# The upper plane of x1 moves from GpSimd to ScalarE, and five queues are reordered around it

## The diff under test

ScalarE's x1_to_planes takes the index of the plane, and ScalarE now makes both planes of x1: plane 0 behind the gating, plane 1 behind h_high. GpSimd's x1_upper_plane is no longer called in the loop (its call in the first slot stays). On ScalarE hidden chunk 5 goes ahead of modulate_x and h_high, and chunks 6 and 7 stay behind them, with x1's plane 1 between. On VectorE both halves of x are centred and scaled before the statistics of y, which stood between them. In SyncE's queue the read of m's rows goes ahead of y's transposing read, and the store of x1's planes stands behind the store of y's moments. The first two slots and the last ones get small reorderings of the same kind.

```diff
--- before.py
+++ after.py
@@ -439,14 +439,15 @@
                     planes_to_memory(s + A)
                 if live(s, B):
                     statistics_out("m", s + B)
-                if live(s, A):
-                    planes_to_tokens(s + A)
                 if live(s, B):
                     statistics_in("m", s + B)
+                if live(s, A):
+                    planes_to_tokens(s + A)
+                if live(s, A):
+                    statistics_out("y", s + A)
                 if live(s, O):
                     x1_to_memory(s + O)
                 if live(s, A):
-                    statistics_out("y", s + A)
                     statistics_in("y", s + A)
                 if live(s, E):
                     store(s + E, (p + E) % RING)
@@ -510,8 +511,8 @@
                 low(0, 6)
                 upper_plane(0)
                 x1_upper_plane(0)
+                inverse_std("y", 3)
                 inverse_std("x", 5)
-                inverse_std("y", 3)
 
             def slot(s, p):
                 if live(s, 0):
@@ -524,8 +525,6 @@
                 if live(s, 0):
                     for k in range(2, 4):
                         low(s, k)
-                if live(s, O):
-                    x1_upper_plane(s)
                 if live(s, 0):
                     low(s, 4)
                 if live(s, A):
@@ -696,10 +695,10 @@
                 wait(act, y_ready, s + A + 1)
                 nc.scalar.activation(plane(0), y_bits(0), ACT.Copy).then_inc(planes_ready, 1)
 
-            def x1_to_planes(s):
+            def x1_to_planes(s, j=0):
                 planes_free(act, "x1", s + O)
                 act.wait_ge(x1_ready, s + O + 1)
-                nc.scalar.activation(plane(0), x1_bits((s + O) % RING, 0), ACT.Copy).then_inc(x1_planes_ready, 1)
+                nc.scalar.activation(plane(j), x1_bits((s + O) % RING, j), ACT.Copy).then_inc(x1_planes_ready, 1)
 
             def first_slot():
                 hidden_relu(0, 0)
@@ -732,9 +731,11 @@
                         hidden(s, k)
                     affine_y(s - 1)
                     hidden_relu(s, 2)
-                    hidden_square(s, 2)
+                    hidden_relu(s, 3)
                     z_high(s)
-                    hidden_high(s, 2)
+                    for k in range(2, 4):
+                        hidden_square(s, k)
+                        hidden_high(s, k)
                 if ends(s):
                     hidden(s, 0)
                     hidden(s, 1, 2)
@@ -748,27 +749,37 @@
                 if live(s, 0) and s > 1:
                     hidden_relu(s, 0)
                     hidden_square(s, 0)
-                if live(s, O) and s > 1:
+                if live(s, A) and s > 1:
                     z_high(s)
                 if live(s, 0) and s > 1:
                     hidden_high(s, 0)
                     hidden(s, 1)
                     hidden(s, 2)
+                if live(s, O) and not live(s, A):
+                    z_high(s)
                 if live(s, A):
                     y_to_planes(s)
                 if live(s, 0):
-                    hidden(s, 3)
-                    hidden(s, 4)
+                    for k in range(4 if s == 1 else 3, 5):
+                        hidden(s, k)
                 if live(s, A):
                     gating(s)
-                if live(s, O):
+                if live(s, A):
                     x1_to_planes(s)
+                if live(s, 0):
+                    hidden(s, 5)
                 if live(s, X):
                     modulate_x(s, p)
                     h_high(s)
+                if live(s, A):
+                    x1_to_planes(s, 1)
                 if live(s, 0):
-                    for k in range(5, F):
-                        hidden(s, k)
+                    hidden(s, 6)
+                if live(s, O) and not live(s, A):
+                    x1_to_planes(s)
+                    x1_to_planes(s, 1)
+                if live(s, 0):
+                    hidden(s, 7)
                 if live(s, B):
                     modulate_m(s, p)
                     m_high(s, p)
@@ -1018,9 +1029,9 @@
                     spike_pass(s, 0)
                 if s == 1:
                     spike_pass(s, 1)
+                    scan(s, p)
                     spike_pass(s, 2)
                     normalise("y", s - 1, p)
-                    scan(s, p, [0])
                 if live(s, O):
                     gated(s)
                 if live(s, E) and s > 1:
@@ -1054,12 +1065,11 @@
                 if live(s, X):
                     centre("x", s, p, 0)
                     centre("x", s, p, 1)
-                if live(s, A):
-                    stats_of("y", s)
                 if live(s, X):
                     scale("x", s, 0)
                     scale("x", s, 1)
                 if live(s, A):
+                    stats_of("y", s)
                     stats_settled("y", s)
                     moments_of("y")
                 if live(s, S):
@@ -1114,10 +1124,10 @@
                 scale("x", 0, 0)
                 scale("x", 0, 1)
                 m_low(0, 0)
-                h_low(0)
                 stats_of("y", 0)
                 stats_settled("y", 0)
                 moments_of("y")
+                h_low(0)
                 stats_of("x", 0)
                 stats_settled("x", 0)
                 moments_of("x")
```

More of the change, by code:

```diff
@@ L441, in slot @@
                     statistics_out("m", s + B)
+                if live(s, B):
+                    statistics_in("m", s + B)
                 if live(s, A):
                     planes_to_tokens(s + A)
-                if live(s, B):
-                    statistics_in("m", s + B)
+                if live(s, A):
+                    statistics_out("y", s + A)
                 if live(s, O):
```

## The program it belongs to

```python
# x: 8 x 1024 x 256 (8192 tokens), float32; mod = silu(c) @ wmod gives sa, ca, ga, sb, cb, gb per batch
h = layernorm(x) * (1 + ca) + sa
q, v, g = h @ Wq.T, h @ Wv.T, h @ Wg.T
state = decay_scan(v, decay)              # along the tokens, state = decay * state + v
y = layernorm(q * state, ln_gamma, ln_beta) * silu(g)
x = x + ga * (y @ Wo.T)                   # x1 in the kernel
m = layernorm(x) * (1 + cb) + sb
hidden = square(relu(m @ W_fc.T))         # 256 -> 1024
drive = hidden @ W_proj.T                 # 1024 -> 256
out = x + gb * spikes(drive) / 5          # spikes: a count of five thresholds that drive passes
```

## Baseline

| what | value |
|---|---|
| median of 3 runs | 659.77 us (658.85 to 661.04) |
| the profiled execution | 653.26 us, span 651.5 us |
| TensorE matmul busy | 591.1 us (91%) |
| VectorE busy | 542.9 us (83%) |
| ScalarE busy | 421.7 us (65%) |
| GpSimd busy | 304.6 us (47%) |
| mean granted clock | 0.958 |

### One profiled run, no edit

The page is one execution under the profiler, slowest core; times in us unless marked ns, Lnnn a source line. Parts: engine busy times, 40 slices in busy tenths (PEclk is TensorE's granted clock), DMA queues, the critical chain, the costliest instruction groups (busy, mean ns, idle before and its releaser), DMA issues.

```text
span 651.5 us, 7235 instructions
## 1 busy us (share of the span) xinstructions
PE 591.1 (91%) x2465; PEld 467.7 (72%) x2465; DVE 542.9 (83%) x858; ACT 421.7 (65%) x577; POOL 304.6 (47%) x259
## 2 busy tenths in 40 slices
PE   8998998769899898989989898998979899979995
PEld 7776886558678686867868686886858678757774
DVE  5598875988979889799988989899987887786566
ACT  4336753675766668577766857767774776685751
POOL 2663553453537346263734635463562627262540
PEclk8989999779989898999989999999979989999998
DMA  9402252665483646646454554835463452621200
GB/s 351 180 22 95 66 193 71 198 172 143 129 227 79 149 152 161 172 131 167 148 149 152 154 171 129 225 106 126 160 173 118 130 130 51 176 80 50 66 32 32
DMA packets 91764, 88.21 MB, mean 135 GB/s; under 512 B 70096, under 2 KB 70096, under 8 KB 91472
## 3 DMA queue, kind: packets, MB, share of 16 engines
q1 hardware_dynamic: 91440, 86.96, 46.6%
q10 hardware_dynamic: 288, 0.79, 0.3%
HBM read 50.87 MB, written 22.72 MB: 113 GB/s over the span
## 4 chain that ended last, share of the span: by engine, by line
PE 44%; DVE 27%; ACT 12%; DMA 8%; issue 7%; POOL 1%; SPq 1%; DVEq 0%; ACTq 0%
PE drive L1233 18%; PE fc_ps L1195 12%; PE pair L1195 12%; DVE h L880 4%; DMA by_token<-y_planes 3%; DVE stats_y L859 3%; ACT hidden_f L623 3%; ACT h L681 3%; DMA y_planes<-by_token 2%; DVE spikes L916 2%; ACT hidden_f L630 2%; DVE stats_m L859 2%; DVE x L944 2%; ACT by_token L697 2%; DVE drive L916 1%
## 5 line engine op out<-in xcount | busy, mean ns | idle before, releaser
L487 POOL TENSOR_TENSOR sq_lo<-hidden_f,sq_hi 128x512 fp32r<-128x512 f32 x111 | 163.5, 1477 | 191.4 <-ACT sq_hi L634 190.2
L1195 PE MATMUL fc_ps<-m_hi,fc_hi 128*128 128x512 f32 x256 | 108.2, 423 | 46.9 <-ACT hidden_f L623 46.2
L623 ACT ACTIVATE hidden_f<-fc_ps 128x512 f32<-128x512 f32 x128 | 75.0, 586 | 79.8 <-PE fc_ps L1195 79.8
L1195 PE MATMUL fc_ps<-m_hi,fc_lo 128*128 128x512 f32 x256 | 105.4, 412 | 0.0
L1233 PE MATMUL drive<-sq_hi,proj_hi 128*128 128x512 f32 x256 | 104.3, 408 | 0.8 <-DVE x L933 0.8
L1233 PE MATMUL drive<-sq_hi,proj_lo 128*128 128x512 f32 x256 | 103.3, 403 | 0.0
L1233 PE MATMUL drive<-sq_lo,proj_hi 128*128 128x512 f32 x256 | 102.8, 402 | 0.0
L1195 PEld LDWEIGHTS fc_ps<-m_hi,fc_hi 128*128 128x128 f32 x256 | 50.1, 196 | 67.8 <-ACT hidden_f L623 56.5
L1195 PE MATMUL fc_ps<-m_lo,fc_hi 128*128 128x512 f32 x256 | 84.6, 413 | 0.0
L634 ACT ACTIVATE sq_hi<-hidden_f 128x512 fp32r<-128x512 f32 x128 | 80.6, 630 | 3.7 <-DVE hidden_f L989 0.2
L630 ACT ACTIVATE hidden_f<-hidden_f 128x512 f32<-128x512 f32 x124 | 78.3, 633 | 3.8
(11 more groups left out here) (129 smaller groups left out, 1080.0 us busy)
## 6 DMA issues: line engine op xcount, KB each, us to landing
xt<-x_tok SPq DMA_DIRECT2D x16, 512.0 KB, 6.0
xc<-x_ch SPq DMA_DIRECT2D x16, 512.0 KB, 7.3
rows_m<-stat_rows_m SPq DMA_DIRECT2D x15, 512.0 KB, 4.6
out_ch<-x SPq DMA_DIRECT2D x15, 512.0 KB, 5.3
h<-x_ch SPq DMA_DIRECT2D x14, 512.0 KB, 6.7
rows_x<-stat_rows_x SPq DMA_DIRECT2D x14, 512.0 KB, 5.1
x_planes<-by_token SPq DMA_DIRECT2D x14, 512.0 KB, 3.7
y_planes<-by_token SPq DMA_DIRECT2D x13, 512.0 KB, 2.8
```

The costliest lines, as they stand in the source:

```text
L487: nc.gpsimd.tensor_tensor(sq_lo[:, k, :], sq[:, k % SQ, :], sq_hi[:, k, :].bitcast(F32), ALU.subtract).then_inc(sq_lo_ready, 1)
L623: nc.scalar.activation(relu[:, k % RELU, :], half(fc_ps, k % 2), ACT.Relu).then_inc(relu_ready, 1)
L1195: last = nc.tensor.matmul(out, w[:, columns:columns + P], x, start=i == 0, stop=i == n - 1)
```

## Timing with the edit

The edit saved 4.4% of the run time.

The changed kernel takes 631.3 us (median of 4 runs, 629.35 to 633.55) against 660.4 us for the kernel before (median of 4 runs, 658.85 to 661.23). The ratio is 0.956, with a 95% interval from 0.9525 to 0.960: 29 us faster. Ratios in this text leave out one run of the kernel before, 665.51 us, which lay over 1.5% above its fastest. Its profiled execution took 633.55 us, span 631.8 us, at a mean granted clock of 0.986. The two profiled executions lie only 20 us apart, since the one of before (653.26 us) is 7 us faster than that kernel's median.

A forecast was written before the change was run, and what follows sets the result against it. TensorE has the most work and in steady slots stands still once for ScalarE; 659.8 - 34 (relu wait) + 10 (time given back) - 4 (clock) = 632 us, between 617 and 650 us; faster 0.88, within 0.3% 0.04, slower 0.08.

The forecast's parts named there:

- The main cause: TensorE's 2.84 us wait at hidden chunk 7 for chunk 5's relu goes in about 12 slots: 34 us off.
- the clock: Over the whole run, fewer pauses lift the mean granted clock a little from 0.958: 4 us off.
- The time given back: ScalarE's extra plane leaves TensorE waiting about 0.8 us at projections and m's high part in 12 slots: 10 us added.
- the rows of y: In the queue they come later, behind the store of x1's planes, but still before they are needed; no time counted.
- The copy and the centring: GpSimd's 2.05 us copy slows VectorE's two subtractions centring x to 3.99 us; moving it helps ready h some 3 us sooner.
- The slower case: h no sooner, ScalarE's chain to m's high part sets the slot: 2.06 us added, 1.39 saved, 668 us; slower given 0.08.

## Review

### Why the prediction was right in its total, and where it was wrong inside

**The main cause, as forecast.** The prediction said that TensorE stands still 2.84 us per slot because the relu of hidden chunk 5 stood behind modulate_x and h_high in ScalarE's list, and that the change takes this wait away, for 34 us in all. It was so: TensorE's waits for relus fell from 46.2 us to 6.8 us, and the kernel from 660.4 to 631.3 us. Moving chunk 5 ahead of modulate_x, and nothing else, took the old kernel from 656.9 to 617.8 us (ratio 0.939). ScalarE had room for it: its 2.30 us of idle before modulate_x took the 1.8 us of a chunk (three operations of about 0.6 us).

**The wait was sized about right, the clock too small.** With chunk 5's move alone the waits for relus fell by 34.5 us (46.2 to 11.7), which is the 34 us forecast for this term. New waits of 7.9 us came at the projections. TensorE's busy time for the same matmuls fell by 8.8 us, from 591.1 to 582.3 us. Together that is 35 us, against 34 us between the two profiled spans (651.5 and 617.5 us); the other 5 of the 39 us come in because the profiled run of the kernel before was faster than its median, and that of the kernel with the move slower. I had given the clock 4 us. What it costs shows in the timeline of the kernel before, in TensorE's rows after two of the waits:

```profile
330.71 0.80 PE L1195 MATMUL fc_ps<-m_hi,fc_hi 128*128 128x512 f32 x1 [2.84 <-ACT hidden_f L623]
331.31 0.63 PE L1195 MATMUL fc_ps<-m_hi,fc_lo 128*128 128x512 f32 x1
331.74 0.63 PE L1195 MATMUL fc_ps<-m_hi,fc_hi 128*128 128x512 f32 x1
...
334.00 0.40 PE L1233 MATMUL drive<-sq_lo,proj_hi 128*128 128x512 f32 x1
334.24 0.39 PE L1233 MATMUL drive<-sq_hi,proj_hi 128*128 128x512 f32 x1
...
368.87 0.51 PE L1195 MATMUL fc_ps<-m_hi,fc_hi 128*128 128x512 f32 x1 [2.84 <-ACT hidden_f L623]
369.21 0.39 PE L1195 MATMUL fc_ps<-m_hi,fc_lo 128*128 128x512 f32 x1
369.44 0.40 PE L1195 MATMUL fc_ps<-m_hi,fc_hi 128*128 128x512 f32 x1
```

After the first, matmuls start 0.43 us apart, and some 3 us later 0.24 us apart: the engine came out of the wait at the lower of its two clock levels (1.2 GHz) and rose to 2.4. After the second, also of 2.84 us, they start 0.23 us apart at once. Of the ten waits between 177 and 522 us seven were followed by slow matmuls and three were not (those that ended at 293.86, 368.87 and 443.93). Between 145 and 528 us the mean granted clock was 0.96; in the changed kernel between 142 and 506 us it was 1.00. The profiled run of the kernel before, at 0.958, was among its faster ones. Over the 14 runs of that kernel beside the experiments the mean granted clock lay between 0.943 and 0.961, and the time moved with it: 653.95 us at 0.961, 662.4 at 0.951. The changed kernel's runs had 0.986 to 0.992. The clock's part was not measured by itself.

**The time given back was forecast for the wrong reason and was too small.** I expected about 10 us back, because ScalarE's extra plane stands ahead of chunks 6 and 7. TensorE did get new waits of 22.5 us at the projections, but the plane is not their cause: with the plane back on GpSimd the changed kernel took 630.0 us, the same, and these waits stood at 21.9 us. The cause is a line of the change that the prediction did not speak of: the read of m's rows went ahead of y's transposing read in SyncE's queue. It waits there for m's moments to reach memory, so y's read goes out 4.76 us behind the store of y's planes. VectorE then idles 35.8 us in 12 waits for y's tokens, m is scaled late, and chunk 7's low part and m's high part end the slot. With only these two transfers put back in their old order the kernel took 605.6 us, VectorE's wait was 3.7 us, and the waits at the projections were 4.5 us. This order costs 24 to 26 us, so the change keeps 29 of the 53 to 55 us that its other parts bring.

The prediction also misread the queue in one point. It said that the rows of y come later than before, behind the store of x1's planes. In the kernel before, the moments of y and the read of its rows both stood behind that store; the change takes the moments ahead of it and leaves the read behind. No time hung on it: VectorE's waits for y's rows were 6.1 us before and 6.6 us after.

**The copy and the centring.** I took GpSimd's copy of x1's plane as what slows VectorE's centring of x (3.99 us for the pair of subtractions). The copy is over half of the slowing, 1.6 of 2.7 us, and a subtraction is the rest. Without the copy the pair takes 1.28 us. With the copy back in the changed kernel it takes 2.40 us, the copy being over by then and GpSimd's next subtraction, of chunk 4, running beside it. In the kernel before, the centring met both, the copy (to 361.52) and this subtraction; the first row below is the subtraction:

```profile
361.46 1.77 POOL L487 TENSOR_TENSOR sq_lo<-hidden_f,sq_hi 128x512 fp32r<-128x512 f32 x1
...
351.80 1.39 DVE L859 BATCH_NORM_STATS2 stats_m<-by_token 128x6 f32<-128x256 f32 x4
...
352.04 2.06 POOL L493 COPY by_token<-y 128x1024 uint16<-128x1024 uint16 x1 [2.13 <-DVE y L953]
```

The Trainium skill, SBUF — State Buffer, section SBUF: two separate sides, says that a VectorE instruction with two SBUF inputs and a GpSimd instruction that reads SBUF take one shared port pair as an exclusive lock, and that the later one is fully blocked. The traces agree: the centring, with two inputs, took 3.99, 2.40 or 1.28 us by what GpSimd was doing, and the subtraction took 1.77 to 1.84 us beside it, where such a subtraction alone took 1.3 us. The statistics of m, with one input, took 1.39 us although a GpSimd copy ran beside them for 1.15 us, as long as those of y with GpSimd idle (1.39 to 1.41 us). The worth of taking the plane off GpSimd is small: 7 us with y's read first (612.9 against 605.6 us), none in the changed kernel.

**Why the total came out.** I forecast 632 us and 631.3 us was measured. That the numbers meet is luck: the sum held because its errors cancel. More was gained on the wait, the clock and VectorE than I had counted, and 24 to 26 us were lost to the order of two transfers, where I had 10 for ScalarE's plane. The slower case, in which ScalarE's longer list sets the slot, did not occur: in the changed kernel ScalarE waits 1.70 us for m ahead of its last work.

**What stays open.** With h scaled ahead of y's statistics and y's read first, putting chunk 5 back costs about 5 us (610.4 against 605.6 us), where its move alone on the old kernel gained 39. The natural reading is that h's earlier readiness ends most of the same wait, but VectorE's new order was not run alone on the old kernel, nor were the store of x1's planes behind y's moments and the reorderings of the first slots. Of the 12 us between chunk 5's move alone (617.8) and the best kernel here (605.6), 7 are the plane, and the rest is not divided among them. In that best kernel TensorE was busy 340.4 of the 344 us between 140 and 484 us, so in its steady slots little is left to gain from waits.

### What to carry to other kernels

When an in-order engine waits for a late input while another engine waits for something that it has ready, move the ready piece into the wait first, and alone: here that one move gave 39 us, and the change that held it, with further moves on ScalarE, VectorE, GpSimd and SyncE's queue, gave 29. In a shared transfer queue worked off in program order, a transfer that must wait for its data delays those behind it (here a wait of 3.12 us for m's moments), so ask of each swap which of the two is on the path and how long the one in front will wait. Two remedies for one wait do not add up (39 us alone, about 5 us beside the other). Undo each in a kernel whose other limits are gone, or a move worth 7 us looks worth nothing.

### What the runs showed of the hardware

Over 13 runs on two chips the kernel before differed by up to 10 us (653.95 to 664.0 us), with granted clocks from 0.961 to 0.945, whereas the kernel with y's read first, at 0.990 to 0.993, stayed within 1 us in its four runs (605.3 to 606.3 us). The kernel before is the one in which TensorE pauses 2.84 us or more in every slot, and a pause of the same length was followed by slow matmuls in one slot and not in another. That the pauses cause the spread fits this but is not shown: four other runs of the same kernel lay within 2.4 us.
